# A bias carried by the last row of the weights instead of a matmul per tile

## What was changed

The matmul that added the first bias to each expert tile is gone. The last column of the normalised rows is set to one, and the last row of each expert's first weights is replaced by the bias. Since a normalised row sums to zero, its last value is minus the sum of the others, so the old last row of the weights is subtracted from all the other rows: TensorE broadcasts that row into a PSUM bank, and VectorE subtracts it from the weights ahead of their split. The bank comes from the ring of the first stage, which goes from four to three. The split of the first weights comes later than that of the second ones, and the order of VectorE's and ScalarE's parts is another.

```diff
--- before.py
+++ after.py
@@ -21,7 +21,7 @@
 GUESS = float(0x5F3759DF)
 MAGIC = 12582912.0
 FAR = 1.0e6
-RING = 4
+RING = 3
 PRING = 3
 CHUNKS = 3
 GATHERED = 3
@@ -37,21 +37,23 @@
 
 
 
-BASES = {3: 12, 4: 23, 5: 34, 6: 45}
-FRONT = ((0, 1, 1), (1, 1, 1), (3, 1, 1), (4, 2, 1), (5, 1, 1), (6, 2, 1))
-BACK = ((9, 1, 1), (10, 2, 1), (11, 1, 0), (13, 2, 1), (14, 1, 0), (17, 1, 0))
-EXPS = ((2, 0, 1),)
-SQUARES = ((7, 2, 2), (8, 2, 1))
-NORMS = ((10, 2, 2), (11, 2, 1))
-RANKS, ONE_HOT = 12, 16
-LAST_EXP, WEIGHTS = 16, 18
-STARVED = 8
-FIRST_FRONT = {1: ((6, 0, 4), (7, 0, 10)), 2: ()}
-FIRST_BACK = {1: (), 2: ((10, 1, 1), (11, 2, 1), (12, 1, 0), (14, 2, 1), (15, 1, 0), (18, 1, 0))}
-FIRST_EXPS = {1: ((6, 0, 1),), 2: ((8, 0, 1),)}
-FIRST_SQUARES = {1: ((7, 0, 7),), 2: ((9, 0, 4), (10, 2, 1))}
-FIRST_NORMS = {1: ((8, 0, 7),), 2: ((11, 2, 2), (12, 2, 1))}
-FIRST_RANKS = {1: (8, 9), 2: (13, 17)}
+BASES = {3: 13, 4: 24, 5: 35, 6: 46}
+FRONT = ((0, 2, 1), (1, 1, 0), (2, 2, 1), (3, 2, 2), (4, 2, 1))
+BACK = ((7, 1, 1), (8, 2, 1), (9, 1, 0), (10, 0, 1), (12, 0, 1), (16, 1, 1), (18, 1, 0))
+EXPS = ((1, 0, 1),)
+SQUARES = ((5, 2, 2), (6, 2, 1))
+NORMS = ((8, 2, 2), (9, 2, 1))
+RANKS, ONE_HOT = 10, 17
+FIRST_FRONT = {1: ((4, 0, 4), (5, 0, 10)), 2: ()}
+FIRST_BACK = {1: (), 2: ((10, 2, 1), (11, 1, 0), (12, 0, 1), (14, 1, 1), (15, 1, 0), (18, 1, 0)),
+              6: ((53, 1, 1), (54, 2, 1), (55, 1, 0), (56, 0, 1), (57, 1, 1), (58, 1, 0), (60, 1, 0))}
+FIRST_EXPS = {1: ((4, 0, 1),), 2: ((7, 0, 1),)}
+FIRST_SQUARES = {1: ((6, 0, 7),), 2: ((8, 0, 7),)}
+FIRST_NORMS = {1: ((7, 0, 7),), 2: ((10, 2, 2), (11, 2, 1))}
+FIRST_RANKS = {1: (8, 9), 2: (12, 18), 6: (56, 59)}
+
+STARVED = {7: ((2, 0, 4), (1, 1, 6)), 8: ((1, 1, 4), (2, 0, 5), (1, 1, 1), (2, 0, 5), (2, 1, 2))}
+LAST_EXP, WEIGHTS = 12, 16
 BEHIND = 8
 PACE = 0.72
 
@@ -239,6 +241,7 @@
         ti = sb("ti", [P, 3, LEVELS], I32)
         eqt = sb("eqt", [P, P])
         oh = sb("oh", [P, P], F32R)
+        pair = sb("pair", [P, E], F32R)
         br = sb("bias_rows", [P, HID + D], F32R)
         gx = sb("gx", [P, SLOTS, SLOT_W])
         xr = sb("xr", [P, GT, D])
@@ -275,7 +278,8 @@
         ln_back = [sb(f"ln_back_{i}", [P, GT]) for i in range(4)]
 
         s_w = [sem(f"s_w{e}") for e in range(E)]
-        s_whi, s_wlo, s_brows, s_bhi, s_blo = (sem(k) for k in ("s_whi", "s_wlo", "s_brows", "s_bhi", "s_blo"))
+        s_whi1, s_whi2, s_wlo, s_brows, s_bhi, s_blo, s_row, s_less = (
+            sem(k) for k in ("s_whi1", "s_whi2", "s_wlo", "s_brows", "s_bhi", "s_blo", "s_row", "s_less"))
         s_const, s_wcat, s_attn, s_gw, s_gb, s_edge, s_gwr = (
             sem(k) for k in ("s_const", "s_wcat", "s_attn", "s_gw", "s_gb", "s_edge", "s_gwr"))
         s_sums, s_gwc, s_fold, s_blk, s_wt_p, s_wt, s_m, s_mcat, s_csum, s_centred = (
@@ -320,7 +324,7 @@
             return bank[i % RING]
 
         def row_bank(i):
-            return bank[RING + i % PRING]
+            return bank[RING + 1 + i % PRING]
 
         rank_bank = bank[7][:, 0:GT * E]
         count_bank = bank[7][:, GT * E:GT * E + E]
@@ -391,8 +395,10 @@
 
             def load_expert(e):
                 at = slice(e * WIDTH, (e + 1) * WIDTH)
-                sp.dma_start(w1lo[:, at].bitcast(F32).rearrange("p (c m) -> p c m", c=KC),
-                             w1[e].rearrange("(c p) m -> p c m", p=P)).then_inc(s_w[e], 16)
+                lo = w1lo[:, at].bitcast(F32)
+                sp.dma_start(lo[:, 0:HID], w1[e][0:P, :]).then_inc(s_w[e], 16)
+                sp.dma_start(lo[0:P - 1, HID:WIDTH], w1[e][P:D - 1, :]).then_inc(s_w[e], 16)
+                sp.dma_start(lo[P - 1:P, HID:WIDTH], b1[e:e + 1, :]).then_inc(s_w[e], 16)
                 sp.dma_start(w2lo[:, at].bitcast(F32).rearrange("p (c m) -> p c m", c=HC),
                              w2[e].rearrange("(c p) m -> p c m", p=P)).then_inc(s_w[e], 16)
 
@@ -403,7 +409,7 @@
             sp.dma_start(gateb[:, :], gate_b.partition_broadcast(P)).then_inc(s_gb, 16)
             sp.wait_ge(s_const, 24)
             for i in (0, P // 2):
-                sp.dma_start(btmp[i:i + E, 0:HID], b1).then_inc(s_brows, 16)
+                sp.dma_start(btmp[i:i + E, 0:HID], w1[:, D - 1, :]).then_inc(s_brows, 16)
                 sp.dma_start(btmp[i:i + E, HID:HID + D], b2).then_inc(s_brows, 16)
             load_expert(2)
             load_expert(3)
@@ -639,11 +645,15 @@
             act.wait_ge(s_wt_p, 1)
             act.activation(wt[:, :, :].rearrange("p a m -> p (a m)"), bank[6][:, :], ACT.Copy).then_inc(s_wt, 1)
 
-            def split_high(e):
+            def split_high2(e):
                 at = slice(e * WIDTH, (e + 1) * WIDTH)
-                act.wait_ge(s_w[e], 32)
-                act.activation(w1hi[:, at], w1lo[:, at].bitcast(F32), ACT.Copy).then_inc(s_whi, 1)
-                act.activation(w2hi[:, at], w2lo[:, at].bitcast(F32), ACT.Copy).then_inc(s_whi, 1)
+                act.wait_ge(s_w[e], 64)
+                act.activation(w2hi[:, at], w2lo[:, at].bitcast(F32), ACT.Copy).then_inc(s_whi2, 1)
+
+            def split_high1(e):
+                at = slice(e * WIDTH, (e + 1) * WIDTH)
+                act.wait_ge(s_less, 2 * e + 2)
+                act.activation(w1hi[:, at], w1lo[:, at].bitcast(F32), ACT.Copy).then_inc(s_whi1, 1)
 
             def turned_out(i):
                 act.wait_ge(a_turn, i + 1)
@@ -678,9 +688,9 @@
                 for seven, t0, t1, i in pieces_of(g):
                     act.dma_start(seven_rows(x2d, seven)[:, t0:t1, :], gx[:, BASE[g] + i:BASE[g] + i + t1 - t0, 0:D]
                                   ).then_inc(s_x2st[g % 2], 16)
-                if 1 <= g < LAST:
-                    load_x(act, g + 1)
                 for i in range(n_g):
+                    if i == 3 and 1 <= g < LAST:
+                        load_x(act, g + 1)
                     if at + i:
                         act.wait_ge(s_sq, at + i)
                     act.activation(squares[:, :] if g else square_bank, gx[:, BASE[g] + i, 0:D], ACT.Square,
@@ -693,7 +703,7 @@
                 act.wait_ge(s_rstd, g + 1)
                 act.wait_ge(s_x2st[g % 2], 16 * sum(XN[g % 2:g + 1:2]))
                 for i in range(n_g):
-                    v = gx[:, BASE[g] + i, 0:D]
+                    v = gx[:, BASE[g] + i, 0:D - 1]
                     act.activation(v, v, ACT.Identity, bias=nbias[:, i:i + 1], scale=rstd2[:, i:i + 1]
                                    ).then_inc(s_nr, 1)
                     yield
@@ -703,18 +713,18 @@
                     next(parts)
 
             exp_of, square_of, normal_of = ([f(g) for g in range(GROUPS)] for f in (exps, square, normalise))
-            split_high(0)
+            split_high2(0)
             for i in range(len(ITEMS)):
                 turned_out(i)
                 if i:
                     product_out(i - 1)
-                if i == 3:
-                    split_high(1)
-                if i == 5:
+                if i == 4:
                     act.wait_ge(s_brows, 64)
                     act.activation(br[:, :], btmp[:, :], ACT.Copy).then_inc(s_bhi, 1)
-                if i in (6, 9, 12, 15, 26, 30):
-                    split_high({6: 2, 9: 3, 12: 4, 15: 5, 26: 6, 30: 7}[i])
+                if i in (3, 6, 9, 13, 16, 26, 30):
+                    split_high2({3: 1, 6: 2, 9: 3, 13: 4, 16: 5, 26: 6, 30: 7}[i])
+                if 12 <= i <= 33 and i % 3 == 0:
+                    split_high1((i - 12) // 3)
                 if i == 22:
                     run(exp_of[0], 1)
                 if 33 <= i < 33 + FIRST:
@@ -762,10 +772,10 @@
 
             def parts(s, where):
 
+                for g, count in planned(s, where, FIRST_NORMS, NORMS):
+                    run(normal_of[g], count)
                 for g, count in planned(s, where, FIRST_EXPS, EXPS):
                     run(exp_of[g], count)
-                for g, count in planned(s, where, FIRST_NORMS, NORMS):
-                    run(normal_of[g], count)
                 for g, count in planned(s, where, FIRST_SQUARES, SQUARES):
                     run(square_of[g], count)
 
@@ -844,12 +854,27 @@
                     if step == 0:
                         yield
 
-            def split_low(e):
+            def split_low1(e):
                 at = slice(e * WIDTH, (e + 1) * WIDTH)
-                for i, (hi, lo) in enumerate(((w1hi, w1lo), (w2hi, w2lo))):
-                    dve.wait_ge(s_whi, 2 * e + 1 + i)
-                    dve.tensor_tensor(lo[:, at], lo[:, at].bitcast(F32), hi[:, at].bitcast(F32), ALU.subtract
-                                      ).then_inc(s_wlo, 1)
+                dve.wait_ge(s_whi1, e + 1)
+                dve.tensor_tensor(w1lo[:, at], w1lo[:, at].bitcast(F32), w1hi[:, at].bitcast(F32), ALU.subtract
+                                  ).then_inc(s_wlo, 1)
+
+            def split_low2(e):
+                at = slice(e * WIDTH, (e + 1) * WIDTH)
+                dve.wait_ge(s_whi2, e + 1)
```

(91 more changed lines are left out.)

## The program it belongs to

```python
def layernorm(x):
    m = mean(x, axis=-1); v = var(x, axis=-1)
    return (x - m) / sqrt(v + 1e-5)

# x is 6250 x 256; of the edges only the first 6250 matter: row, col = src[:6250], dst[:6250]
xt = (layernorm(x) @ weight).reshape(n, 4, 64)
alpha = softmax(leaky_relu(alpha_l(xt[row]) + alpha_r(xt[col]), 0.01), axis=1)
x = x + broadcast(einsum('nh,nhd->nd', alpha, xt[col]))     # the same 64 values for each of 4 heads
z = layernorm(x)
probs = softmax(z @ gate_w + gate_b)                         # 8 experts, the best two of them per row
for e in range(8):
    h = gelu(z @ W1[e] + b1[e])                              # 256 -> 512
    y = h @ W2[e] + b2[e]                                    # 512 -> 256
    out += weight_of(row, e) * y
x = x + out
```

## The kernel as it stood

| | us |
|---|---|
| median of 3 runs | 648.88 (645.72 to 649.41) |
| the profiled execution | 645.51, span 643.8, mean granted clock 0.896 |
| TensorE busy | 507.6 (79%) |
| VectorE busy | 352.0 (55%) |
| ScalarE busy | 303.0 (47%) |
| GpSimd busy | 308.1 (48%) |

### One profiled run, no edit

How to read it: one execution, slowest core, us unless ns; L and a number is a source line. 1 busy time by engine, 2 the same in 40 slices (tenths; PEclk the granted TensorE clock), 3 DMA queues, 4 the chain that set the end, 5 groups by cost and what they waited for, 6 DMA issues and landing times.

```text
span 643.8 us, 13337 instructions
## 1 busy us (share of the span) xinstructions
PE 507.6 (79%) x3181; PEld 440.6 (68%) x3181; DVE 352.0 (55%) x1170; ACT 303.0 (47%) x678; POOL 308.1 (48%) x352
## 2 busy tenths in 40 slices
PE   5777999493202899899899999999999999999000
PEld 4555667383201699798799899989999999998000
DVE  2782872027570785675675656543334366777532
ACT  2574685242222757647648657454444444442000
POOL 6500017474067377377377370520000577777773
PEclk9898999698555899899899999999999999999655
DMA  8919798742325447248248262442223478888962
GB/s 259 356 46 311 223 308 269 258 121 71 123 73 167 159 154 247 85 156 256 79 163 260 94 205 91 163 148 73 77 68 107 140 207 268 265 266 246 285 207 90
DMA packets 84871, 114.97 MB, mean 179 GB/s; under 512 B 12932, under 2 KB 72780, under 8 KB 84672
## 3 DMA queue, kind: packets, MB, share of 16 engines
q1 hardware_dynamic: 49136, 54.98, 27.1%
q0 software_dynamic: 13440, 34.36, 17.5%
q10 hardware_dynamic: 22224, 24.78, 11.6%
HBM read 64.69 MB, written 49.47 MB: 177 GB/s over the span
## 4 chain that ended last, share of the span: by engine, by line
PE 52%; issue 11%; POOL 11%; DVE 9%; DMA 8%; ACT 5%; ACTq 2%; POOLq 0%; SPq 0%; DVEq 0%
PE bank L1365 6%; PE bank L1366 6%; PE bank L1370 6%; PE bank L1396 6%; PE bank L1390 6%; PE bank L1391 6%; PE bank L1379 5%; POOL dispatched_rows L600 5%; PE bank L1282 4%; PE bank L1244 4%; PE bank L1367 3%; DMA xr<-x,edge 2%; POOL gx L614 2%; ACT squares L686 2%; DMA xa<-x 2%
## 5 line engine op out<-in xcount | busy, mean ns | idle before, releaser
L600 POOL DMA_INDIRECT dispatched_rows<-gx,posi x98 | 103.7, 1058 | 112.7 <-issue 37.4
L614 POOL DMA_INDIRECT gx<-expert_rows,posi x98 | 100.0, 1021 | 110.3 <-DMA expert_rows<-yb 86.0
L1174 DVE TENSOR_TENSOR xTlo<-bank,xThi 128x256 fp32r<-128x256 f32 x105 | 44.5, 423 | 142.9 <-ACT xThi L732 142.5
L1390 PE MATMUL bank<-w2hi,hThi 128*128 x420 | 105.5, 284 | 0.4 <-DVE yb L1201 0.4
L1391 PE MATMUL bank<-w2lo,hThi 128*128 x420 | 104.9, 282 | 0.0
L741 ACT ACTIVATE hb<-bank 128x512 f32<-128x512 f32 x105 | 62.7, 597 | 74.8 <-PE bank L1370 72.8
L1365 PE MATMUL bank<-w1hi,xThi 128*128 x210 | 94.5, 450 | 1.8 <-ACT xThi L732 0.8
L732 ACT ACTIVATE xThi<-bank 128x256 fp32r<-128x256 f32 x105 | 40.1, 382 | 116.5 <-PE bank L1244 115.6
L1366 PE MATMUL bank<-w1lo,xThi 128*128 x210 | 85.2, 406 | 0.0
L1181 DVE TENSOR_TENSOR hTlo<-bank,hThi 128x512 fp32r<-128x512 f32 x105 | 71.8, 683 | 21.7 <-ACT hThi L753 20.7
L1390 PEld LDWEIGHTS bank<-w2hi,hThi 128*128 128x128 f32 x420 | 79.9, 190 | 5.0 <-issue 0.5
(11 more groups left out here) (203 smaller groups left out, 823.8 us busy)
## 6 DMA issues: line engine op xcount, KB each, us to landing
xin<-dispatched_rows SPq DMA_DIRECT2D x105, 128.0 KB
expert_rows<-yb ACTq DMA_DIRECT2D x105, 128.0 KB
xa<-x SPq DMA_DIRECT2D x7, 896.0 KB, 9.3
gnn_rows<-gx ACTq DMA_DIRECT2D x7, 896.0 KB, 5.8
xr<-gnn_rows SPq DMA_DIRECT2D x49, 128.0 KB, 3.9
out<-xr SPq DMA_DIRECT2D x49, 128.0 KB, 3.3
xr<-x ACTq DMA_DIRECT2D x5, 896.0 KB, 8.1
transformed_rows<-xt SPq DMA_DIRECT2D x7, 604.0 KB, 5.3
```

The lines of the kernel that those rows point to most:

```text
L600: pool.indirect_dma_start(xs, bass.IndirectOffsetOnAxis(posi[:, k, i:i + 1], 0), gx[:, SLOT[k], 0:D], None, bounds_check=XS_ROWS - 1, oob_ ...
L614: pool.indirect_dma_start(gx[:, c + i * GT, 0:D].bitcast(I32), None, ys, bass.IndirectOffsetOnAxis(posi[:, k, i:i + 1], 0), bounds_check=X ...
L1390: pe.matmul(o, lhs, weights(w2hi, at, c * D, D), start=c == 0, stop=False)
```

## Forecast, written ahead of the run

The prediction took TensorE to bound the kernel from about 205 to 590 us. Minus 14 and 2 (matmul), plus 4 (added work), minus 4 (earlier attention) made minus 16 from 649: 633 us, 8 times in 10 between 620 and 646.

## Measured

The edit cost 8.0% of the run time.

The kernel after takes 699.38 us (697.28 to 701.55), the kernel before 647.31 us beside it: the ratio is 1.0803, with a 95% interval of 1.0744 to 1.0861. It is 52 us slower, where 16 us faster was forecast.

The account below looks back on a forecast made before the run.

Parts of the forecast that it names:

- Added, before the loop ... I charge 4 us: Before the loop: 16 VectorE subtractions, some 11 us, mostly in idle time; with TensorE's waits, lost bank, later statistics: plus 4 us.
- The strongest way to the other side: First stage held back 20 us or more, VectorE's new order starves TensorE: 656 us; slower by over 1% had chance 0.09.
- The matmul's term: Expert tiles: each loses its 512-column bias matmul, 0.18 us a tile; 70 to 77 tiles give 13 to 14 us.
- The order of the parts: Between first and second group: the second group's attention work moves from slots 6 and 7 to 4 and 5, minus 4 us.
- The end: Final combine: starts when 77 tiles are stored; 98 GpSimd gathers take 127 us, so the end follows tile 77, not 105.
- The 2 us: At the end of the kernel: about 2 us more may come from the short wait for the last tiles.
- The sum of minus 16 us: Whole kernel: minus 14, minus 2, plus 4, minus 4, from 649 to 633 us.

## Looking back

### Why the prediction was wrong

**The main cause was not in the sum.** To make room for the bias row, the change cuts the load of each expert's first weights into 128, 127 and 1 rows. The 127-row load moves 25 GB/s with the DMA engines busy for 0.07 of their time, about one of 16, and for most of that time SyncE's queue stands at the issue of the next transfer: 66 us over the eight experts. ScalarE waits 61 us for the second weights behind it, and the first expert tile starts to load at 189.7 us instead of 118.5. With the 127 rows loaded as 112 and 15, and nothing else changed, the kernel takes 629.25 us instead of 699; it is called the mended kernel below. The cut alone, put into the kernel before, makes it 720.09 us, 73 us slower. With the one-row load moved to ScalarE's queue and the 127 rows kept, the time stayed at 698.05 us. So the 127-row load explains the whole of the slowdown.

The Trainium skill, page "DMA: Bandwidth & Descriptors", section "Why a DMA increments its semaphore by 16 and not by 1", says that a transfer uses the largest number of engines up to 16 that divides the slowest dimension of both sides, and names 127 partitions as a case with one engine. This case agrees: a share of 0.07 and 25 GB/s with 127 rows, and no hold left with 112 and 15.

**The step that failed: "Added, before the loop ... I charge 4 us".** For what the change adds to the first stage, the prediction listed VectorE's subtractions, the lost bank and the later statistics. It put the cut of the load, which the diff shows, at nothing, without a reason. The bytes of the load are the same, but its shape is not, and 4 us became 71 us. What was listed was sized about right: with all sixteen subtractions and broadcasts in place, the first expert tile starts to load at 121.1 us in the mended kernel, and at 125.3 us with the bias matmul put back into it, 2.6 and 6.8 us later than before (118.5 us). These are single profiles: the kernel before without its first bias matmul, whose first stage is the same, has 116.6 us.

**The strongest way to the other side** named broadcasts and subtractions that hold back the first stage by 20 us or more, and a time of 656 us. The stage was right, the mechanism was not: what held it was a DMA, the stage lost 71 us, and the kernel took 699.38 us.

**The matmul's term was too large.** The prediction took 0.18 us a tile from the matmul's 3% of the chain, 13 to 14 us up to the 77th tile. Leaving the matmul out of the kernel before gave 8.4 us, and putting it back into the mended kernel cost 8.1 us (about 5 if each is measured against its own runs of before). The share of the chain was what the line occupied, not what its removal gave: in the order of before, TensorE's waits for VectorE's low parts rose from 7.3 to 15.3 us when the tile became shorter. The stretch from the second group's first tile to the first final gather shrank by 5.6 us; with the 8.0 us of added waiting that makes 13.6 us by estimate, close to the 13 to 14 forecast. So the time that the matmul frees may have been sized rightly; what failed was to take all of it as gained.

**The order of the parts was priced in one place only.** The prediction gave it 4 us, in the stretch between the first and the second group. That stretch did shrink by 2.6 us in the mended kernel (82.1 to 79.5 us). But the mended kernel with the bias matmul put back is still 9.4 us faster than before (7 to 16 by the interval), and the gain shows in the stretch from the second group's first tile to the first final gather: 303.8 us before, 293.4 us in the mended kernel with the matmul, 285.2 us without it. Whether the order alone makes this gain, or other edits of the change have a part, stays open.

**The end was read rightly.** The prediction said that the time follows the 77th tile, since the final gathers fill GpSimd from there on. From the first of these gathers to the end of the span it takes 139.3 us before, 139.1 after and 139.5 in the mended kernel. The 2 us that were to come from a shorter wait for the last tiles did not come.

The sum of minus 16 us lies close to the 17.8 us that the mended kernel gains, but that is luck, since its terms erred in opposite ways: the matmul gave about 8 us instead of 14 to 16, and all the rest about 9 instead of none.

### What to carry to other kernels

When a load is cut to make room for one row, look at the count of rows in each piece: here 127 rows of 2 KB took about ten microseconds at 25 GB/s, while 112 and 15 showed no hold at all. When a DMA's issue is long, look at the transfer ahead of it in the queue: here the line that carried the time was not the one that caused it. And read a diff's DMAs for their shape, not only for their bytes, before its arithmetic is priced.

### What the runs showed of the hardware

In these kernels the issue of a transfer was held up by a slow one ahead of it on the same queue: the same one-row load was issued in 8.9 us (median) behind 127 rows and in 0.25 us behind 112 and 15. The hold goes with the place in the queue: with the one-row load moved to ScalarE's queue, the load of the second weights took 8.9 us to issue instead.

TensorE's granted clock in 40 to 60 us of the kernel after is 0.50 (the 1.2 GHz level) with 8.54 us busy, behind 20 us at 0.85 with 6.41 us busy. The kernel before has 1.00 there (the 2.4 GHz level) with 15.40 us busy, behind 20 us at 0.83 with 14.49 us busy, and with 112 and 15 rows it is 0.91 with 13.71 us busy. What share of the 71 us the lower clock has was not told apart from the waits.
